# Ternary feed-forward layer: the second layer norm's weight and bias moved from GpSimd to VectorE

## The chip, the cores and the metric

The kernel runs on one core of a Trainium2 chip. The metric is the device time of one execution in microseconds (us); the time before is the median of three runs.

## What is computed

The reference is a two-layer decoder of six sublayers: time mixing, attention over a memory, a ternary feed-forward network, a state-space layer, attention with context, and a mixture of experts. The change touches the third only. Its core, for 4 batches of 512 tokens, 512 features and 2048 inner features:

```
def bitlinear158(x, w, b):
    xq = act_quant(rms_norm(x))
    wq = weight_quant(w)
    return jnp.einsum('bsd,od->bso', xq, wq) + b

h = jax.nn.silu(bitlinear158(x, w1, b1))
h = jax.nn.gelu(h, approximate=False)
h = layer_norm(h, ln_g, ln_b)
return bitlinear158(h, w2, b2)
```

`layer_norm` is (h - mean) / sqrt(var + eps) * ln_g + ln_b over the 2048 inner features. `act_quant` scales each token by 127 over its largest absolute value, rounds and clips. The weights are rounded to -1, 0, 1.

## The kernel before, in words

The six sublayers are six stages, A to F, run one after the other with a barrier between them; the residual goes through DRAM. Stage C, the function `ternary_ffn` (from L590), lies from about 673 to 1192 us of the span. It works on one batch at a time; a batch is 4 row tiles (TT = 4) of 128 tokens, so the wide tensors are `h` and `g`, [128, 4, 2048] in float32.

Per batch b:

- VectorE: `statistics` (L888) and `quantise_rows` (L892) make the first layer norm of the rows `ln.xn` (L123), their largest values (L647), seven tiny operations on 128x4 tiles, the `factors` (L652 to L661), and round to the grid (`to_grid`, L665 and L667, two operations a tile of 128x512).
- ScalarE casts to bf16 (L761), TensorE turns (L822), ScalarE moves (L767), TensorE multiplies by the ternary w1 (L838).
- VectorE takes the result out of PSUM (`first_half`, L914); ScalarE does SiLU and GELU in place (L773, L776); VectorE takes mean and variance (L922, L926) and signals `var2`; ScalarE takes the root (L780) and signals `sd2`.
- VectorE `normalise` (L929): the reciprocal `rstd` (L931), and for each of 4 tiles one `tensor_scalar`, g = (h - mean) * rstd (L935). Tile i of `g` may be overwritten only once ScalarE has cast tile i of the batch before (`second.q_ready`, from L790).
- GpSimd: for each tile, g * ln_g (L732) and g + ln_b (L734), which signals `h_ln`. After the four tiles it waits for the residual rows `x` and adds b2 to them, 4 operations of 128x512 (L737).
- ScalarE squares g (`second.square`, L638), VectorE takes its largest values (`largest`, L938, through L647); both wait for `h_ln`.
- VectorE `quantise` (L942): the seven `factors` and `to_grid` on 4 tiles of 128x2048; ScalarE casts (L790) and moves (L794) around TensorE's turns (L850) and product with w2 (L856).
- VectorE `add` (L947, L951): x += product * scale, after all four b2 additions (`b2_added`). TensorE's L856 of tile i waits for `added` of tile i - 2 (its PSUM bank). SyncE stores x (L711) and loads the next batch's rows (L713).

What sets the order is VectorE's own program, written out by hand. After batch 0's first half it is:

```
normalise(0)
statistics(1)
quantise_rows(1)
with dve.Fori(0, B - 2) as b:
    first_half(b + 1, lambda i: largest(b, i))
    quantise(b)
    normalise(b + 1)
    statistics(b + 2)
    add(b)
    quantise_rows(b + 2)
first_half(B - 1, lambda i: largest(B - 2, i))
quantise(B - 2)
normalise(B - 1)
add(B - 2)
(largest(B - 1, i) for each i, quantise(B - 1), add(B - 1))
```

(own.turn and own.end, which only keep count, are left out.) So `normalise` is called four times: once ahead of the loop, twice in it, once behind it. Only the last call is followed closely by `largest` of the same batch. In the first three, GpSimd's work on `g` lies beside `statistics`, `add` and `quantise_rows` on VectorE.

Of the kernel before, what the change touches and what calls it, by code (L numbers as in the profile page):

```python
# [13 lines left out]
ALU = mybir.AluOpType  # L14
# [11 lines left out]
TT = T // P  # L26
# [563 lines left out]
def ternary_ffn(nc, ps, ident, identb, ones, eps, x_in, x_out, dram):  # L590


    with ExitStack() as ctx:
        st = Stage(nc, ctx, "ff")
# [6 lines left out]
        rows = st.sb("rows", [P, 3, F_IN])  # L601
        b2 = st.sb("b2", [P, H])
        h = st.sb("h", [P, TT, F_IN])
        g = st.sb("g", [P, TT, F_IN])
# [6 lines left out]
        mv = st.sb("mv", [P, TT, 2])  # L611
        pause = st.sb("pause", [P, 1])
        sd, rstd = st.sb("sd", [P, TT]), st.sb("rstd", [P, TT])
# [57 lines left out]
        second = Quantiser(2, F_IN, mean_w[:, 1:2])  # L671
# [10 lines left out]
        h_act = st.sem("h_act")  # L682
        var2 = st.sem("var2")
        sd2 = st.sem("sd2")
        h_norm = st.sem("h_norm")
        h_ln = st.sem("h_ln")
        o_ready, added = st.sem("o_ready"), st.sem("added")
        v_own, g_own = st.sem("v_own"), st.sem("g_own")
        block = st.block()
        HALF = F_IN // 2  # L690

# [3 lines left out]
        @block.sync  # L695
        def _(sp):
            sp.dma_start(ln.xn[:, :, :], rows_of(x_in, 0)).then_inc(ln_in, 16)
            sp.dma_start(raw["w1T"], dram["w1T"].rearrange("(c p) o -> p c o", p=P)).then_inc(w_in[0], 16)
            sp.dma_start(raw["w2T"], dram["w2T"].rearrange("(c p) o -> p c o", p=P)).then_inc(w_in[1], 16)
            sp.dma_start(rows[:, :, :], dram["ffn_rows"].rearrange("(a r) o -> a r o", a=1)  # L700
                         .to_broadcast([P, 3, F_IN])).then_inc(rows_in, 16)
            sp.dma_start(b2[:, :], dram["ffn_b2"].to_broadcast([P, H])).then_inc(rows_in, 16)
            sp.dma_start(x[:, :, :], rows_of(x_in, 0)).then_inc(x_in_s, 16)

            def load_rows(b):
                sp.wait_ge(first.q_ready, 1 + TT * b)
                sp.dma_start(ln.xn[:, :, :], rows_of(x_in, b)).then_inc(ln_in, 16)

            def renew_x(b):
                sp.wait_ge(added, 1 + TT * b + TT)  # L710
                sp.dma_start(rows_of(x_out, b), x[:, :, :]).then_inc(x_out_s, 16)  # L711
                sp.wait_ge(x_out_s, 1 + 16 * b + 16)
                sp.dma_start(x[:, :, :], rows_of(x_in, b + 1)).then_inc(x_in_s, 16)  # L713

            load_rows(1)
            with sp.Fori(0, B - 2) as b:
                load_rows(b + 2)
                renew_x(b)
            renew_x(B - 2)
            sp.wait_ge(added, 1 + TT * B)  # L720
            sp.dma_start(rows_of(x_out, B - 1), x[:, :, :]).then_inc(x_out_s, 16)
            sp.wait_ge(x_out_s, 1 + 16 * B)

        @block.gpsimd
        def _(pool):
            own = Chain(pool, g_own, TT)
            pool.wait_ge(rows_in, 33)
            with pool.Fori(0, B) as b:
                own.turn(b)
                for i in range(TT):  # L730
                    pool.wait_ge(h_norm, 1 + TT * b + i + 1)
                    own.inc(pool.tensor_tensor(g[:, i, :], g[:, i, :], rows[:, 1, :], ALU.mult))  # L732
                    own.wait()
                    pool.tensor_tensor(g[:, i, :], g[:, i, :], rows[:, 2, :], ALU.add).then_inc(h_ln, 1)  # L734
                pool.wait_ge(x_in_s, 1 + 16 * b + 16)
                for i in range(TT):
                    pool.tensor_tensor(x[:, i, :], x[:, i, :], b2[:, :], ALU.add).then_inc(b2_added, 1)  # L737
                own.end()

        @block.scalar  # L740
        def _(act):
# [129 lines left out]

        @block.vector
        def _(dve):
            own = Chain(dve, v_own, 50)

            def ternary_grid(k, n):

# [49 lines left out]
                last.then_inc(var2, 1)  # L927

            def normalise(b):  # L929
                dve.wait_ge(sd2, 1 + b + 1)  # L930
                own.inc(dve.reciprocal(rstd[:, :], sd[:, :]))  # L931
                own.wait()
                for i in range(TT):
                    dve.wait_ge(second.q_ready, 1 + TT * b - TT + i + 1 if not isinstance(b, int) or b else 1)
                    dve.tensor_scalar(g[:, i, :], h[:, i, :], mv[:, i, 0:1], rstd[:, i:i + 1],  # L935
                                      ALU.subtract, ALU.mult).then_inc(h_norm, 1)

            def largest(b, i):  # L938
                dve.wait_ge(h_ln, 1 + TT * b + i + 1)
# [16 lines left out]
            first_half(0, lambda i: ternary_grid(1, "w2T") if i == TT - 1 else None)  # L956
            dve.wait_ge(w_done[1], 2)
# [4 lines that stand above are left out]
                own.turn(b)  # L962
# [6 lines that stand above are left out]
                own.end()  # L969
            own.turn(B - 2)  # L970
# [4 lines that stand above are left out]
            for i in range(TT):  # L975
# [1471 lines left out]
def build(nc, dram, out):  # L2447

    res = nc.dram_tensor("residual", (B * T, H), F32, kind="Internal").ap()
    with ExitStack() as ctx:  # L2450
# [24 lines left out]
        for s in STAGES:  # L2475
            to = out if s == STAGES[-1] else res
            if s == "A":
                time_mix(nc, ps, ident, eps, at, to, dram["tm_cols"],
                         {"r": dram["Wr"], "k": dram["Wk"], "v": dram["Wv"], "o": dram["Wo"]})
            elif s == "B":  # L2480
                memory_attention(nc, ps, ident, eps, at, to, dram["ctx"], dram["ctxT"], dram["mask"])
            elif s == "C":
                ternary_ffn(nc, ps, ident, identb, ones, eps, at, to, dram)
            elif s == "D":
                mamba(nc, ps, ident, eps, at, to, dram)
            elif s == "E":
                context_attention(nc, ps, ident, identb, eps, eps6, at, to, dram)
            elif s == "F":
                experts(nc, ps, ident, ones, eps, at, to, dram)
            at = to  # L2490
# [41 lines left out]
```

## Time and profile before

| | us |
|---|---|
| median of 3 runs | 5652.93 |
| lowest and highest | 5648.96, 5654.13 |
| the profiled execution, its own time | 5648.57 |
| its span | 5646.8 |
| VectorE busy over the span | 2972.5 (53%) |
| GpSimd busy over the span | 1731.2 (31%) |
| TensorE matmuls busy over the span | 4366.9 (77%) |
| stage C, from its first load to the next stage's | 519 |

Busy time is a share of the whole span, and the six stages have different limits. To judge a change in one stage, its own stretch is read: the timeline gives each operation's start and duration, and, in brackets, how long its engine idled before it and which operation released it. A line `x4` merges four instructions in a row; its duration runs from the first start to the last end.

### The profile page before, as it was taken

How to read it: one execution, taken by the hardware profiler on the slowest of the kernel's cores; microseconds unless marked ns; L12 is line 12 of the kernel's file. 1: busy time of each engine (PE TensorE's matmuls, PEld its weight loads, DVE VectorE, ACT ScalarE, POOL GpSimd, SP SyncE). 2: the span in 40 equal slices, each digit the busy share in tenths (PEclk: the TensorE clock that was granted, in tenths of full speed). 3: DMA queues.
4: the chain of work that ended last, by engine and by line, in shares of the span. 5: the costliest groups of instructions: out<-in, count | busy, mean ns of one | idle time of the engine just before them, and what ended most of it. 6: DMA issues, size and time to landing. Idle time of an engine off the chain costs nothing. (4 is left out here: it accounts for less than half of the span.)

```text
span 5646.8 us, 52625 instructions
## 1 busy us (share of the span) xinstructions
PE 4366.9 (77%) x14031; PEld 2225.9 (39%) x14032; DVE 2972.5 (53%) x4283; ACT 1833.4 (32%) x3130; POOL 1731.2 (31%) x1236
## 2 busy tenths in 40 slices
PE   4555623456767778677999999999997579999996
PEld 2222211122322223233554554554554345555553
DVE  7884376638769496674454453453552472222222
ACT  2121244434334342433442452452451002222221
POOL 1110033418559193770000000000000066665663
PEclk8787866788989899898999999999997589999998
DMA  1002400030010200103000001001003018888876
GB/s 53 22 7 84 163 25 23 15 134 10 23 60 0 82 0 23 59 8 118 16 23 22 16 1 38 23 1 38 15 1 108 27 47 197 191 205 204 199 140 156
DMA packets 163481, 363.76 MB, mean 64 GB/s; under 512 B 12016, under 2 KB 47472, under 8 KB 156016
## 3 DMA queue, kind: packets, MB, share of 16 engines
q1 hardware_dynamic: 120304, 261.05, 13.6%
q0 software_dynamic: 43008, 100.69, 9.2%
q8 instruction: 78, 1.28, 0.1%
q14 instruction: 91, 0.75, 0.0%
HBM read 272.57 MB, written 89.13 MB: 64 GB/s over the span
## 5 line engine op out<-in xcount | busy, mean ns | idle before, releaser
L1236 PE MATMUL ps<-mb_ring,ident 128*128 128x512 f32 x1024 | 545.5, 682 | 318.3 <-POOL mb_ring L1125 275.0
L1880 POOL TENSOR_SCALAR rt_at_row<-rt_count,rt_slot_row 128x128 f32<-128x128 f32 x128 | 83.0, 666 | 2035.8 <-DVE rt_entry L2119 2035.1
L1116 POOL TENSOR_TENSOR mb_ring<-mb_u,mb_bcs 128x2048 f32<-128x2048 f32 x128 | 578.0, 4518 | 31.3 <-PE ps L1236 30.6
L2374 PE MATMUL ps<-sp_w_gu,sp_xgT 128*128 x1536 | 530.0, 489 | 1.1 <-ACT sp_xgT L2325 0.8
L1236 PEld LDWEIGHTS ps<-mb_ring,ident 128*128 128x128 f32 x1024 | 210.2, 215 | 651.2 <-POOL mb_ring L1125 300.5
L1176 ACT ACTIVATE ps<-mb_dt,mb_neg_a 128x511 f32<-128x511 f32 x512 | 329.5, 681 | 323.9 <-DVE ps L1273 233.4
L1604 PE MATMUL ps<-ca_pT,ca_v 128*128 128x512 f32 (+3 forms) x1024 | 411.0, 526 | 0.6 <-ACT ca_pT L1501 0.5
L1490 ACT ACTIVATE ca_prob<-ps,ca_ntop,ca_q_scale 128x640 f32<-128x640 f32 (+3 forms) x256 | 267.4, 1044 | 417.5 <-DVE ca_ntop L1691 335.9
L1273 DVE TENSOR_TENSOR_SCAN ps<-ps,mb_ring 128x1024 f32<-128x1024 f32 x160 | 367.4, 2296 | 60.2 <-ACT ps L1176 54.5
L2303 POOL DMA_INDIRECT out_rows<-sp_y,sp_out_idx x192 | 308.1, 1605 | 176.9 <-POOL sp_out_idx L2297 164.1
L2392 PE MATMUL ps<-sp_w_d,sp_hidT 96*128 x768 | 361.3, 593 | 0.0
L2374 PEld LDWEIGHTS ps<-sp_w_gu,sp_xgT 128*128 128x128 f32 x1536 | 278.3, 191 | 156.1 <-issue 4.5
L2424 DVE TENSOR_TENSOR sp_hid<-ps,sp_act_g 128x192 f32<-128x192 f32 x192 | 68.6, 357 | 499.9 <-ACT sp_act_g L2334 499.9
L1687 DVE TENSOR_REDUCE ca_top<-ps 128x1 f32<-128x640 f32 (+3 forms) x256 | 261.2, 1020 | 78.1 <-PE ps L1584 78.0
L2416 DVE TENSOR_SCALAR sp_y<-ps,ex_slot_share 128x512 f32<-128x512 f32 x192 | 144.1, 751 | 258.6 <-PE ps L2392 220.8
L2325 ACT ACTIVATE sp_xgT<-ps 128x512 f32<-128x512 f32 x192 | 114.6, 597 | 469.6 <-PE ps L2363 469.4
L1579 PE MATMUL ps<-ca_kT,ca_qT 128*128 128x512 f32 x512 | 263.2, 596 | 3.0 <-ACT ca_v L1513 2.3
L1567 PE MATMUL ps<-ca_wq,ca_xT 128*128 128x512 f32 x512 | 238.1, 611 | 16.8 <-issue 11.9
L1594 PE MATMUL ps<-ident,ca_prob 128*128 128x128 f32 x1664 | 225.3, 274 | 23.5 <-DVE ca_prob L1700 23.5
L2292 POOL DMA_INDIRECT sp_xg<-xn_rows,sp_idx x192 | 193.6, 1008 | 161.0 <-POOL sp_idx L2288 151.8
L1273 DVE TENSOR_TENSOR_SCAN mb_ring<-ps,mb_ring 128x1024 f32<-128x1024 f32 x96 | 218.6, 2277 | 45.8 <-POOL mb_ring L1116 45.8
L732 POOL TENSOR_TENSOR ff_g<-ff_g,ff_rows 128x2048 f32<-128x2048 f32 x16 | 80.5, 5030 | 523.3 <-DVE ff_g L935 523.3
(390 smaller groups left out, 7755.5 us busy)
## 6 DMA issues: line engine op xcount, KB each, us to landing
sp_w_gu<-in_guT SPq DMA_DIRECT2D x64, 768.0 KB, 6.9
mb_bcs<-bc_rows SPq DMA_DIRECT2D x32, 1024.0 KB, 11.4
sp_w_d<-in_downT SPq DMA_DIRECT2D x64, 384.0 KB, 8.6
mb_ring<-residual SPq DMA_DIRECT2D x8, 1024.0 KB, 5.8
sp_parts<-out_rows SPq DMA_DIRECT2D x8, 1024.0 KB, 7.5
tm_x_rows<-in_x SPq DMA_DIRECT2D x4, 1024.0 KB, 5.2
residual<-tm_x SPq DMA_DIRECT2D x4, 1024.0 KB
ma_ln_xn<-residual SPq DMA_DIRECT2D x4, 1024.0 KB
```

The costliest lines, as they stand in the source:

```text
L1116: pool.tensor_tensor(ring[:, s:s + 2, :, :].rearrange("p s n t -> p (s n) t"), u[:, d % 2, :].rearrange("p (a t) -> p a t", a=1).to_broadc ...
L1176: last = act.activation(da(k)[:, i, 1:], dt[:, d, 1:], ACT.Exp, scale=neg_a[:, d, 2 * j + i:2 * j + i + 1])
L1236: last = pe.matmul(ps[:, d % 2, :], ident, slot(k)[:, i, :], start=(j == 0 and i == 0), stop=(j == PU - 1 and i == 1))
L1273: dve.tensor_tensor_scan(h, da(k).rearrange("p n t -> p (n t)"), db, 0.0, ALU.mult, ALU.add).then_inc(scanned, 1)
L1490: act.activation(prob[:, k % 2, 0:w], ps[:, 2 * (k % 2):2 * (k % 2) + 2, :].rearrange("p a n -> p (a n)")[:, 0:w], ACT.Exp, bias=ntop[:, k ...
L1567: last = pe.matmul(ps[:, j % 4, :], src[:, c, i * P:(i + 1) * P], w, start=(c == 0), stop=(c == HC - 1))
L1579: pe.matmul(ps[:, 2 * (k % 2), :], q, kT[:, h // HG, 0:MEM], start=True, stop=True)
L1604: last = pe.matmul(ps[:, 6 + h % 2, s0:T], v[:, m, h // HG * DH:(h // HG + 1) * DH], pT[h % 2][:, m, s0:T], start=(m == 0), stop=(m == KT ...
L1687: own.inc(dve.tensor_reduce(top[:, k % 2:k % 2 + 1], ps[:, 2 * (k % 2):2 * (k % 2) + 2, :].rearrange("p a n -> p (a n)")[:, 0:w], AX.X, AL ...
L2303: pool.indirect_dma_start(out_rows[s % ACCS], bass.IndirectOffsetOnAxis(ap=out_idx[s][:, 0:1], axis=0), y[s][:, :], None, compute_op=ALU.a ...
L2374: last = pe.matmul(ps[:, 2 + s % 2, 0:2 * FI], xgT[:, s % 2, c, :], w_gu[:, w * HC + c, :], start=(c == 0), stop=(c == HC - 1))
L2392: last = pe.matmul(ps[:, 6 + s % 2, :], hidT[:, s % 2, a, :], w_d[:, w * 2 + a, :], start=(a == 0), stop=(a == 1))
```

## The change

`normalise` no longer uses `tensor_scalar`. As soon as `var2` is there it makes g = (h - mean) * ln_g with one `scalar_tensor_tensor` a tile; after `sd2` and the reciprocal it makes g = g * rstd + ln_b with a second one, which signals `h_ln`. GpSimd's two operations a tile go, with the semaphores `h_norm` and `g_own`. GpSimd keeps only the addition of b2, which now waits only for the row loads.

```diff
         @block.gpsimd
         def _(pool):
-            own = Chain(pool, g_own, TT)
             pool.wait_ge(rows_in, 33)
             with pool.Fori(0, B) as b:
-                own.turn(b)
-                for i in range(TT):
-                    pool.wait_ge(h_norm, 1 + TT * b + i + 1)
-                    own.inc(pool.tensor_tensor(g[:, i, :], g[:, i, :], rows[:, 1, :], ALU.mult))
-                    own.wait()
-                    pool.tensor_tensor(g[:, i, :], g[:, i, :], rows[:, 2, :], ALU.add).then_inc(h_ln, 1)
                 pool.wait_ge(x_in_s, 1 + 16 * b + 16)
                 for i in range(TT):
                     pool.tensor_tensor(x[:, i, :], x[:, i, :], b2[:, :], ALU.add).then_inc(b2_added, 1)
-                own.end()
...
             def normalise(b):
+                dve.wait_ge(var2, 1 + b + 1)
+                for i in range(TT):
+                    dve.wait_ge(second.q_ready, 1 + TT * b - TT + i + 1 if not isinstance(b, int) or b else 1)
+                    own.inc(dve.scalar_tensor_tensor(g[:, i, :], h[:, i, :], mv[:, i, 0:1], rows[:, 1, :],
+                                                     ALU.subtract, ALU.mult))
                 dve.wait_ge(sd2, 1 + b + 1)
                 own.inc(dve.reciprocal(rstd[:, :], sd[:, :]))
                 own.wait()
                 for i in range(TT):
-                    dve.wait_ge(second.q_ready, 1 + TT * b - TT + i + 1 if not isinstance(b, int) or b else 1)
-                    dve.tensor_scalar(g[:, i, :], h[:, i, :], mv[:, i, 0:1], rstd[:, i:i + 1],
-                                      ALU.subtract, ALU.mult).then_inc(h_norm, 1)
+                    dve.scalar_tensor_tensor(g[:, i, :], g[:, i, :], rstd[:, i:i + 1], rows[:, 2, :],
+                                             ALU.mult, ALU.add).then_inc(h_ln, 1)
```

## Rows read from the trace of the kernel before

**Rows 1.** Windows view: stage C; length, busy time of each engine, clock, DMA.
```profile
core 0: us, PE busy (x) PEld busy (x) DVE busy (x) ACT busy (x) POOL busy (x), PEclk, DMA share, GB/s
673.00:1192.00 519.00, 164.74 (x836) 79.20 (x836) 332.48 (x362) 223.83 (x207) 175.77 (x48) 0.65 0.13 47
```
**Rows 2.** Timeline, batch 0's normalise to batch 1's grid: start, duration, operation.
```profile
767.73 0.18 DVE L931 RECIPROCAL ff_rstd<-ff_sd 128x4 f32<-128x4 f32 x1 [0.43 <-ACT ff_sd L780]
767.95 13.47 DVE L935 TENSOR_SCALAR ff_g<-ff_h,ff_mv,ff_rstd 128x2048 f32<-128x2048 f32 x4
...
784.79 15.17 DVE L123 TENSOR_SCALAR ff_ln_xn<-ff_ln_xn,ff_ln_mv,ff_ln_rstd 128x512 f32<-128x512 f32 x4
...
803.34 0.18 DVE L652 RECIPROCAL ff_quant_rms<-ff_quant_rms 128x4 f32<-128x4 f32 x1 [0.88 <-ACT ff_quant_rms L643]
...
808.87 5.28 POOL L737 TENSOR_TENSOR ff_x<-ff_x,ff_b 128x512 f32<-128x512 f32 x4
...
816.18 0.43 DVE L667 TENSOR_SCALAR ff_ln_xn<-ff_ln_xn 128x512 f32<-128x512 f32 x1
```
**Rows 3.** Timeline, batch 0's factors and grid, while GpSimd does nothing.
```profile
716.49 0.17 DVE L652 RECIPROCAL ff_quant_rms<-ff_quant_rms 128x4 f32<-128x4 f32 x1
...
717.62 0.49 DVE L665 TENSOR_SCALAR ff_ln_xn<-ff_ln_xn,ff_quant_f 128x512 f32<-128x512 f32 x1
...
720.71 0.43 DVE L667 TENSOR_SCALAR ff_ln_xn<-ff_ln_xn 128x512 f32<-128x512 f32 x1
```
**Rows 4.** Timeline, first turn of the loop, from TensorE's second product on.
```profile
875.47 6.34 PE L856 MATMUL ps<-ff_tern_w2T,ff_q2T 128*128 128x512 bf16 x16 [1.25 <-ACT ff_q2T L794]
...
892.17 3.58 DVE L935 TENSOR_SCALAR ff_g<-ff_h,ff_mv,ff_rstd 128x2048 f32<-128x2048 f32 x1 [1.86 <-ACT ff_q L790]
...
899.32 6.35 PE L856 MATMUL ps<-ff_tern_w2T,ff_q2T 128*128 128x512 bf16 x16 [10.51 <-DVE ff_x L951]
...
912.69 6.76 DVE L123 TENSOR_SCALAR ff_ln_xn<-ff_ln_xn,ff_ln_mv,ff_ln_rstd 128x512 f32<-128x512 f32 x4
...
922.90 4.92 POOL L737 TENSOR_TENSOR ff_x<-ff_x,ff_b 128x512 f32<-128x512 f32 x4 [4.65 <-DMA ff_x<-residual]
922.92 0.18 DVE L652 RECIPROCAL ff_quant_rms<-ff_quant_rms 128x4 f32<-128x4 f32 x1 [0.98 <-ACT ff_quant_rms L643]
...
930.97 0.43 DVE L667 TENSOR_SCALAR ff_ln_xn<-ff_ln_xn 128x512 f32<-128x512 f32 x1
```
**Rows 5.** Timeline, the same places in the loop's second turn.
```profile
1005.37 4.12 DVE L935 TENSOR_SCALAR ff_g<-ff_h,ff_mv,ff_rstd 128x2048 f32<-128x2048 f32 x1 [1.31 <-ACT ff_q L790]
...
1025.88 7.31 DVE L123 TENSOR_SCALAR ff_ln_xn<-ff_ln_xn,ff_ln_mv,ff_ln_rstd 128x512 f32<-128x512 f32 x4
...
1036.67 0.18 DVE L652 RECIPROCAL ff_quant_rms<-ff_quant_rms 128x4 f32<-128x4 f32 x1 [0.97 <-ACT ff_quant_rms L643]
...
1044.19 0.43 DVE L667 TENSOR_SCALAR ff_ln_xn<-ff_ln_xn 128x512 f32<-128x512 f32 x1
```
**Rows 6.** Timeline, behind the loop: last normalise, add, largest, factors.
```profile
1117.97 4.32 DVE L935 TENSOR_SCALAR ff_g<-ff_h,ff_mv,ff_rstd 128x2048 f32<-128x2048 f32 x1 [1.11 <-ACT ff_q L790]
...
1134.65 0.75 DVE L951 SCALAR_TENSOR_TENSOR ff_x<-ps,ff_quant_c,ff_x 128x512 f32<-128x512 f32 x1 [5.36 <-PE ps L856]
...
1135.32 6.66 DVE L647 TENSOR_REDUCE ff_quant_amax<-ff_g 128x1 f32<-128x2048 f32 x3
...
1145.32 4.93 POOL L737 TENSOR_TENSOR ff_x<-ff_x,ff_b 128x512 f32<-128x512 f32 x4 [0.53 <-DMA ff_x<-residual]
...
1147.19 0.18 DVE L652 RECIPROCAL ff_quant_rms<-ff_quant_rms 128x4 f32<-128x4 f32 x1
...
1150.51 1.29 DVE L665 TENSOR_SCALAR ff_g<-ff_g,ff_quant_f 128x2048 f32<-128x2048 f32 x1
```
**Rows 7.** Groups by form, whole span: busy us, mean ns of one.
```profile
L1307 DVE SCALAR_TENSOR_TENSOR mb_dt<-mb_dt,mb_ring 128x2048 f32<-128x2048 f32 x8 | 18.0, 2288 | 80.8 <-ACT mb_ring L1168 80.8
...
L365 DVE SCALAR_TENSOR_TENSOR tm_mixed_r<-tm_step,tm_col,tm_xT 128x512 f32<-128x512 f32 x16 | 10.9, 740 | 0.0
...
L316 DVE TENSOR_TENSOR tm_ex<-tm_kk,tm_peak 128x512 f32<-128x512 f32 x16 | 11.0, 684 | 0.0
```

More of the change, by code:

```diff
@@ L684, in ternary_ffn @@
         sd2 = st.sem("sd2")
-        h_norm = st.sem("h_norm")
         h_ln = st.sem("h_ln")
         o_ready, added = st.sem("o_ready"), st.sem("added")
-        v_own, g_own = st.sem("v_own"), st.sem("g_own")
+        v_own = st.sem("v_own")
         block = st.block()
@@ L873, in _ @@
         def _(dve):
-            own = Chain(dve, v_own, 50)
+            own = Chain(dve, v_own, 54)
             def ternary_grid(k, n):
```

## The prediction

> **What bounds the kernel now.** The stages run one after the other, so only stage C's length can change. I first read its window: of 519 us VectorE is busy for 332 and GpSimd for 176 [rows 1]; no engine is full, so order and waits decide. Then I read its timeline from one handing-over to the next. The reader is to see two things there.
>
> First, GpSimd's work on `g` is hidden behind other work three times out of four, but it makes VectorE's own work slow. Four TENSOR_SCALAR of 128x512 (L123) take 15.17 us in batch 0 while GpSimd multiplies and adds [rows 2]; one such operation takes 0.49 us when GpSimd is still [rows 3], so four take about 1.91. In the loop's two turns the four take 6.76 and 7.31 us [rows 4, 5]. The seven tiny `factors` and the grid behind them take 13.27 us (803.34 to 816.61) in batch 0 [rows 2] against 4.65 (716.49 to 721.14) with GpSimd still [rows 3]. All this is on the path: the first matmul of the next batch waits for the grid.
>
> Second, in the loop the fourth operation of `normalise` waits for ScalarE's fourth cast [rows 4, 5], and TensorE waits for the `add` that VectorE does behind `normalise`: 10.51 us [rows 4]. A longer `normalise` therefore delays the path at once.
>
> **Price of the new operation.** Two SBUF inputs and 2048 elements with immediate scalar: 2.288 us. A pointer scalar adds 0.056 us at 512 elements (740 against 684) [rows 7]. I take 2.34; ends 2.29 and 2.40 (the adder twice). An operation starts about 0.09 before its forerunner ends (1134.65 + 0.75 against 1135.32 [rows 6]), so four in a row take 3 x 2.25 + 2.34 = 9.1, and the ones with another behind them 9.0.
>
> The page "VectorE: DVE Perf Modes" of the Trainium skill (section "Mode 2×_2P — use both read ports for one tensor") speaks against this change: fp32 can go at double rate only where the second operand is no tensor, which `tensor_scalar` meets and this operation does not. The trace agrees: the 128x2048 TENSOR_SCALAR L665 takes 1.29 us [rows 6] against 2.288 [rows 7]. At that double rate the 23 new operations on the path would be 1.0 us shorter each and the sum below -39 us instead of -15.9; the row decides for the dearer one.
>
> **The sum, part by part.**
>
> *Batch 0's handing-over (once).* The new first pass need not wait for ScalarE's root: it starts at 767.73 - 0.43 = 767.3. Eight operations and the reciprocal (0.2) end at 767.35 + 9.1 + 0.2 + 9.0 = 785.7, where the old four let the next start at 767.95 + 13.47 - 0.09 = 781.3 [rows 2]: +4.4. Then L123 gives back 15.17 - 1.91 = 13.3, and factors and grid 13.27 - 4.65 = 8.6, as GpSimd has nothing left there: batch 0's b2 addition (808.87 in [rows 2]) no longer stands behind `g` and runs once its loads are in, long before. Sum -17.5. The addition then lies near the long reduction L903 and the factors of [rows 3]; reductions are not held up by GpSimd (three at 2.22 each while it works, [rows 6]), so I cost it at nothing, at most 1 if it reaches the factors.
>
> *First turn of the loop.* The fourth first-pass operation cannot start before the cast, 892.17, as now. Behind it stand itself, the reciprocal and the whole second pass: 2.34 + 0.2 + 9.05 = 11.6 us, where 3.58 stood [rows 4], 0.09 of which overlap: +8.1. `statistics`, `add` (with the stores and loads of x queued behind it on SyncE) and TensorE's third product all slip by that. Back come 6.76 - 1.91 = 4.85 on L123 and, on factors and grid, 8.48 (922.92 to 931.40) - 4.65 = 3.8 [rows 3, 4]. That second gain holds only if the b2 addition L737 misses them. It follows the store and load of x, so it slips the whole 8.1, from 922.90 to 931.0; the new grid ends at 931.4 + 8.1 - 8.7 = 930.8. It just misses. Sum -0.6.
>
> *Second turn.* 11.6 - 4.12 + 0.09 = +7.6; back 7.31 - 1.91 = 5.4 and 7.95 (1036.67 to 1044.62) - 4.65 = 3.3 [rows 3, 5]. Sum -1.1.
>
> *Behind the loop.* +11.6 - 4.32 + 0.09 = +7.35. The last add of batch 2 ends at 1134.65 + 0.75 + 7.35 = 1142.75; now GpSimd's last tile is no longer waited for, but the four reductions of `largest` stand behind that add: 3 x 2.22 + 2.28 = 8.9 less the overlap, so factors start at 1151.5 instead of 1147.19: +4.3. The factors took 3.32 beside L737 [rows 6] and take 1.13 with GpSimd still (716.49 to 717.62, [rows 3]): -2.2 since L737 slips to 1145.32 + 7.35 = 1152.7. There it meets the grid's 128x2048 operations: one of its four pieces (4.93 / 4 = 1.2) ahead of the first tile's two operations is the middle, none and two are the ends: 0 to 2.5 us, I take 1.2. Sum +3.3.
>
> The page "SBUF — State Buffer" of the Trainium skill (section "Who interferes with whom") states that VectorE and GpSimd lock their shared port pair for a whole instruction and that the second to come waits in full. By that rule both operations of the first tile would wait for a piece, and the total would be -14.6 instead of -15.9. In batch 0 the four L123 take 3.8 us each [rows 2], which agrees with waits in full.
>
> *TensorE's clock.* TensorE idles some 8 us longer ahead of three of its products. The one behind 10.51 us of idling takes 6.35 us, the one that opens the batch, behind a far longer pause, 6.34 [rows 4]. So I take nothing; bound 1 us each way for each.
>
> Total: -17.5 - 0.6 - 1.1 + 3.3 = -15.9 us. Against the profiled execution's own 5648.57 (span 5646.8) that is 5632.7; this execution lay 4.4 us under the median of the runs, 5652.93, so I forecast 5637.0. A measurement of this kernel can tell about 0.2%, 11.3 us, from no change.
>
> **The rivals.**
>
> 1. *The b2 addition takes the place of the old stall* (within 0.2%). In both turns L737 misses the grid by only 0.2 us. If the x loads come earlier against VectorE or the new operations are dearer, it overlaps the grid, each piece holding an operation for up to 1.2 us. If that eats the 3.8 and 3.3 us in full and the tail takes 2.5 instead of 1.2, the sum is -15.9 + 7.1 + 1.3 = -7.5: 5645.4. For it: this very operation stretches the factors in [rows 4, 5]. Against: it can only touch the grid's last operation or two, about 1 us a turn. 16%.
>
> 2. *The relief does not come* (slower). The price is sure: +4.4, +8.1, +7.6 and +4.3, in all 24.4 us, at `normalise`, where all four second-pass operations stand behind the last cast and TensorE waits behind them. The relief is 21.9 + 8.7 + 8.7 + 1.0 = 40.3. Should VectorE be slow there for another reason than GpSimd's work on `g`, the time would be 5677.3; it is slower than now once less than 24.4 of the 40.3, six tenths, appear. For it: the tiny operations are long only beside L737, which stays. Against: in batch 0, 13.3 us lie in L123, beside nothing but GpSimd's work on `g`. 5%.
>
> The same page and section of the Trainium skill, "SBUF — State Buffer", add that a VectorE operation with two SBUF inputs also waits for a GpSimd operation that reads SBUF. By that rule the new operations could be held up themselves, which is rival 3; no row here shows such a pair.
>
> 3. *The new operations meet GpSimd.* If L737 ran beside them, its four pieces would cost them up to 4.9 us (the length of L737 in [rows 4]) in a batch: 5642 for one such batch, within 0.2%. Against: L737 of batches 1 to 3 follows the add and is over long before the next `normalise`, and batch 0's is free to run from its loads on. 3%.
>
> **How the numbers follow.** My case has 76%. Its own range: the 8 + 5 + 5 + 5 = 23 new operations on the path at 2.29 or 2.40 each, -1.2 to +1.4; tail collision -1.2 to +1.3; one grid operation held in each turn, +2; b2 in batch 0, +1; clock +-3; the median of three runs moves by 2 to 4. Not all together: -8 to +8, 5629 to 5645. Up to rival 1's value and a little above for the runs' own spread: 5629 to 5647. Rival 2 is left out. Faster by over 0.2% means under 5641.6: my case, 0.76, with the luckier part of rival 1, 0.77. Within 0.2%: the rest of rival 1 and rival 3, 0.18. Slower: 0.05.
>
> **What the profile after would show.** Right: L123 at about 1.9 us for four in all batches; the new operations at 2.3 us each; batch 1's first matmul (L838) 17 us earlier; the add's first operation in the turns 7 to 8 us later behind the last cast; factors at 1.1 us; L737 from about the end of the grid on in the turns, and over the grid's start behind the loop; stage C about 503 us long. Wrong: L123 still above 3 us, factors or grid of the turns above 6 us together, operations above 2.5 us, or TensorE's third product much longer than 6.4.

## The result

The changed kernel takes 5637.51 us in the median of 8 runs (5632.05 to 5643.46), the kernel before 5653.15 in 8 runs beside it (5648.04 to 5658.71). The ratio is 0.9973, with a 95% interval of 0.9962 to 0.9984: faster by 15.6 us, where 15.9 were forecast.

The changed kernel's profiled execution took 5643.46 us (span 5641.7), the slowest of its eight, and is only 5.1 us shorter in span than the one before. So stage C is compared by itself, from its first load to the next stage's: 673.82 to 1192.21 before, 675.43 to 1176.47 after, 518.4 against 501.0 us: -17.4. The other stages, whose code is the same, are 12.3 us longer in this execution: 1.6 ahead of stage C, and 2.4, 2.9 and 5.3 in stages D, E and F.

Profile after: in the same windows view as [rows 1], VectorE's 332 us became 321 although it took work over, and GpSimd's 176 became 24.

```profile
core 0: us, PE busy (x) PEld busy (x) DVE busy (x) ACT busy (x) POOL busy (x), PEclk, DMA share, GB/s
675.00:1176.00 501.00, 164.06 (x836) 79.21 (x836) 320.76 (x378) 223.86 (x207) 23.55 (x16) 0.66 0.13 49
```

Timeline of the changed kernel, batch 0's handing-over (answers to [rows 2]). Line numbers move up by 9 from ScalarE's part on; the b2 addition is now L729, the two passes are L924 and L930, `add` is L946.

```profile
712.81 4.93 POOL L729 TENSOR_TENSOR ff_x<-ff_x,ff_b 128x512 f32<-128x512 f32 x4 [270.43 <-DMA ff_x<-residual]
...
768.92 0.30 ACT L771 ACTIVATE ff_sd<-ff_mv,eps 128x4 f32<-128x4 f32 x1 [0.66 <-DVE ff_mv L917]
768.97 9.14 DVE L924 SCALAR_TENSOR_TENSOR ff_g<-ff_h,ff_mv,ff_rows 128x2048 f32<-128x2048 f32 x4
778.03 0.17 DVE L927 RECIPROCAL ff_rstd<-ff_sd 128x4 f32<-128x4 f32 x1
778.23 9.14 DVE L930 SCALAR_TENSOR_TENSOR ff_g<-ff_g,ff_rstd,ff_rows 128x2048 f32<-128x2048 f32 x4
787.29 2.47 DVE L112 BATCH_NORM_STATS2 ff_ln_stats<-ff_ln_xn 128x6 f32<-128x512 f32 x4
...
790.75 1.91 DVE L123 TENSOR_SCALAR ff_ln_xn<-ff_ln_xn,ff_ln_mv,ff_ln_rstd 128x512 f32<-128x512 f32 x4
...
796.04 0.18 DVE L652 RECIPROCAL ff_quant_rms<-ff_quant_rms 128x4 f32<-128x4 f32 x1 [0.88 <-ACT ff_quant_rms L643]
...
800.27 0.43 DVE L667 TENSOR_SCALAR ff_ln_xn<-ff_ln_xn 128x512 f32<-128x512 f32 x1
```

The reader is to see a longer first part and a much shorter rest: four and four new operations of 9.14 us, then L123 in 1.91 us where 15.17 stood, and factors and grid from 796.04 to 800.70, 4.7 us where 13.3 stood. The b2 addition went under the long reduction at 712.8 and ended at 717.74, just ahead of the factors.

The same timeline in the first turn of the loop (answers to [rows 4]):

```profile
874.21 2.35 DVE L924 SCALAR_TENSOR_TENSOR ff_g<-ff_h,ff_mv,ff_rows 128x2048 f32<-128x2048 f32 x1 [3.75 <-ACT ff_q L781]
876.47 0.17 DVE L927 RECIPROCAL ff_rstd<-ff_sd 128x4 f32<-128x4 f32 x1
876.68 9.14 DVE L930 SCALAR_TENSOR_TENSOR ff_g<-ff_g,ff_rstd,ff_rows 128x2048 f32<-128x2048 f32 x4
885.74 2.46 DVE L112 BATCH_NORM_STATS2 ff_ln_stats<-ff_ln_xn 128x6 f32<-128x512 f32 x4
...
889.40 5.40 PE L847 MATMUL ps<-ff_tern_w2T,ff_q2T 128*128 128x512 bf16 x16 [18.55 <-DVE ff_x L946]
...
901.82 1.91 DVE L123 TENSOR_SCALAR ff_ln_xn<-ff_ln_xn,ff_ln_mv,ff_ln_rstd 128x512 f32<-128x512 f32 x4
...
911.43 0.43 DVE L667 TENSOR_SCALAR ff_ln_xn<-ff_ln_xn 128x512 f32<-128x512 f32 x1
...
912.06 4.93 POOL L729 TENSOR_TENSOR ff_x<-ff_x,ff_b 128x512 f32<-128x512 f32 x4 [194.32 <-DMA ff_x<-residual]
```

From the last cast's release (874.21) to `statistics` it is 11.53 us, where it was 3.49; TensorE's third product waits 18.55 us instead of 10.51. The b2 addition misses the grid by 0.2 us (911.86 to 912.06), and in the second turn by 0.18.

And behind the loop (answers to [rows 6]):

```profile
1123.50 8.86 DVE L647 TENSOR_REDUCE ff_quant_amax<-ff_g 128x1 f32<-128x2048 f32 x4
...
1132.27 0.17 DVE L652 RECIPROCAL ff_quant_rms<-ff_quant_rms 128x4 f32<-128x4 f32 x1
...
1133.40 1.29 DVE L665 TENSOR_SCALAR ff_g<-ff_g,ff_quant_f 128x2048 f32<-128x2048 f32 x1
1133.66 8.76 POOL L729 TENSOR_TENSOR ff_x<-ff_x,ff_b 128x512 f32<-128x512 f32 x4 [104.24 <-DMA ff_x<-residual]
1134.72 2.17 DVE L667 TENSOR_SCALAR ff_g<-ff_g 128x2048 f32<-128x2048 f32 x1
1136.81 2.28 DVE L665 TENSOR_SCALAR ff_g<-ff_g,ff_quant_f 128x2048 f32<-128x2048 f32 x1
1136.92 1.91 ACT L781 ACTIVATE ff_q<-ff_g 128x2048 bf16<-128x2048 f32 x1 [9.31 <-DVE ff_g L667]
```

Here the addition does meet the grid. Both sides pay: its four pieces take 8.76 us instead of 4.93, and four grid operations, of which two are shown, 2.2 to 2.3 us instead of 1.2 to 1.3.

### The profile page after: what moved, and what is told of

It reads as the page before. It is cut to its first block and busy times, and to the rows that moved or that the text cites. A ratio compares the mean times of both kernels' runs of the same rounds, so it can differ in the third digit from the quotient of the medians.

```text
span 5641.7 us, 52590 instructions
## 1 busy us (share of the span) xinstructions
PE 4379.4 (78%) x14031; PEld 2230.3 (40%) x14032; DVE 2960.5 (52%) x4299; ACT 1834.3 (33%) x3130; POOL 1579.8 (28%) x1204
## 5 line engine op out<-in xcount | busy, mean ns | idle before, releaser
L2320 ACT ACTIVATE sp_xgT<-ps 128x512 f32<-128x512 f32 x192 | 114.7, 597 | 470.3 <-PE ps L2358 470.1
L1589 PEld LDWEIGHTS ps<-ident,ca_prob 128*128 128x128 f32 x1664 | 195.7, 142 | 112.5 <-issue 83.9
```

The source lines that it names most:

```text
L1589: last = pe.transpose(ps[:, 4 + half, a * P:(a + 1) * P], prob[:, k % 2, m * P:(m + 1) * P], ident)
```

## The experiments

Theory: stage C was held up by GpSimd's work on `g`, which stretched VectorE's operations; the change buys its silence with VectorE time on the path. Main rival: the relief comes from something else, such as the order of the work. "Stage C" is measured as above; the kernels that ran once are read by their stage.

**1. GpSimd's work on g left out, nothing in its place.**

```diff
-                for i in range(TT):
-                    pool.wait_ge(h_norm, 1 + TT * b + i + 1)
-                    own.inc(pool.tensor_tensor(g[:, i, :], g[:, i, :], rows[:, 1, :], ALU.mult))
-                    own.wait()
-                    pool.tensor_tensor(g[:, i, :], g[:, i, :], rows[:, 2, :], ALU.add).then_inc(h_ln, 1)
...
-                                      ALU.subtract, ALU.mult).then_inc(h_norm, 1)
+                                      ALU.subtract, ALU.mult).then_inc(h_ln, 1)
```

> The kernel before with GpSimd's two operations on g left out: the second layer norm lacks its weight and bias, and nothing takes their place on VectorE. Stage C (from its first load to the next stage's) is 518.4 us in the kernel before and 501.0 in the changed one. My theory (GpSimd's work on g holds VectorE up): each 128x512 TENSOR_SCALAR of L123 takes 0.5 us in all batches, L935 1.3 us, the path shortens by 30.5 us at batch 0's handing-over, 10.9 and 11.5 in the two turns and 7 behind the loop, stage C 458 us (450 to 466). Rival (VectorE is slow there for another reason): L123 in batch 0 stays above 3 us each and stage C above 490; only what waited for GpSimd's last tile goes.

Measured: stage C 460.1 us (674.84 to 1134.93). The four places named in the expectation are shorter by 30.2, 11.7, 10.7 and 5.6 us. The sixteen L935 (L926 here) take 1.34 us in the mean instead of 2.99, and L123 of batch 0 is this:

```profile
777.49 1.91 DVE L123 TENSOR_SCALAR ff_ln_xn<-ff_ln_xn,ff_ln_mv,ff_ln_rstd 128x512 f32<-128x512 f32 x4
```

Within the expected 450 to 466, and 30 us from the rival. GpSimd's two operations, which the kernel before hid behind other work three times out of four, cost it 58 us, the wait for its last tile behind the loop included. The change saves 17 of these.

**2. The changed kernel with GpSimd busy again, on a tile that nobody reads.**

```diff
...
+                for i in range(TT):
+                    pool.wait_ge(h_ln, 1 + TT * b + i + 1)
+                    own.inc(pool.tensor_tensor(junk[:, :], junk[:, :], rows[:, 1, :], ALU.mult))
+                    own.wait()
+                    own.inc(pool.tensor_tensor(junk[:, :], junk[:, :], rows[:, 2, :], ALU.add))
+                    own.wait()
                 pool.wait_ge(x_in_s, 1 + 16 * b + 16)
...
```

> The changed kernel, with GpSimd doing the same multiply and add as before, on a tile of its own that nobody reads, started by each h_ln and ahead of the b2 addition. No result waits for it except through the b2 addition behind it. My theory: L123 of batch 0 goes back from 0.48 us each to above 3, factors and grid are stretched again, and stage C goes from 501 to at least 541 us; if two-input operations of VectorE are held up by GpSimd too, the second pass stretches from 2.35 us each to above 5 and the stage reaches 560 to 590. Rival (relief from something else than GpSimd's silence): stage C stays within 5 us of 501.

Measured: stage C 589.5 us (674.95 to 1264.48), the upper end. Its timeline at batch 0's handing-over:

```profile
777.81 17.61 DVE L942 SCALAR_TENSOR_TENSOR ff_g<-ff_g,ff_rstd,ff_rows 128x2048 f32<-128x2048 f32 x4
780.25 6.53 POOL L734 TENSOR_TENSOR ff_junk<-ff_junk,ff_rows 128x2048 f32<-128x2048 f32 x1 [103.49 <-DVE ff_g L942]
786.86 6.42 POOL L736 TENSOR_TENSOR ff_junk<-ff_junk,ff_rows 128x2048 f32<-128x2048 f32 x1
...
798.81 15.17 DVE L123 TENSOR_SCALAR ff_ln_xn<-ff_ln_xn,ff_ln_mv,ff_ln_rstd 128x512 f32<-128x512 f32 x4
...
814.02 2.46 DVE L647 TENSOR_REDUCE ff_quant_amax<-ff_ln_xn 128x1 f32<-128x512 f32 x4
...
818.72 4.25 DVE L659 TENSOR_SCALAR ff_quant_c<-ff_quant_step,ff_mean_w 128x4 f32<-128x4 f32 x1
```

L123 takes 15.17 us again, to the hundredth what [rows 2] have, with no data passing between the engines: the cause is that GpSimd works, not what it delivers. The second pass took 17.61 us instead of 9.14, while its first operation, which no GpSimd work meets, let GpSimd start 2.4 us in. So operations with two SBUF inputs are held up as well, and the reductions are not (2.46 us). The page "SBUF — State Buffer" of the Trainium skill, section "Who interferes with whom", states both, the two-input case against a GpSimd operation that reads SBUF; this trace agrees with it. The 128x4 operation of 4.25 us shows that a small operation is held up as well. Whether work of GpSimd's that only writes SBUF would hold up both kinds of operation was not measured.

**3. The second pass at double rate, its bias left out.**

```diff
-                    dve.scalar_tensor_tensor(g[:, i, :], g[:, i, :], rstd[:, i:i + 1], rows[:, 2, :],
-                                             ALU.mult, ALU.add).then_inc(h_ln, 1)
+                    dve.tensor_scalar(g[:, i, :], g[:, i, :], rstd[:, i:i + 1], None, ALU.mult).then_inc(h_ln, 1)
```

> The changed kernel with the second pass as a tensor_scalar, g * rstd, so that the second layer norm's bias is left out. It prices the new operations on the path. My theory (all four second-pass operations lie on the path in each of the four places): each falls from 2.35 to 1.28 us, four by 4.2, stage C by 17 from 501.0 to 484 (481 to 487). Rival (in the loop and behind it the longer normalise is covered by TensorE's or ScalarE's waits): only batch 0's handing-over shortens, stage C 497.

Measured: stage C 487.6 us (676.73 to 1164.35), 13.4 less instead of 17, just beside the expected range; the rival's 497 is far. Four take 4.87 us instead of 9.14, 4.3 less:

```profile
874.78 4.87 DVE L930 TENSOR_SCALAR ff_g<-ff_g,ff_rstd 128x2048 f32<-128x2048 f32 x4
```

From one turning of the grid by TensorE (L813) to the next, the places shorten by 4.1, 2.9 and 3.4 us, and the rest by about 3. In the first turn, from TensorE's turning of the third tile (L841) to the third product is 15.7 us instead of 19.6, so 3.9 are gained at the place itself and 0.9 lost at TensorE's products around it. All four places pay; the size was over-estimated by what TensorE's clock did meanwhile.

**4. Each tile's two operations together.** In batches 1 to 3 the root is there long before, so nothing forces two passes.

```diff
+            def normalise(b):
+                dve.wait_ge(sd2, 1 + b + 1)
+                own.inc(dve.reciprocal(rstd[:, :], sd[:, :]))
+                for i in range(TT):
+                    dve.wait_ge(second.q_ready, 1 + TT * b - TT + i + 1)
+                    own.inc(dve.scalar_tensor_tensor(g[:, i, :], h[:, i, :], mv[:, i, 0:1], rows[:, 1, :],
+                                                     ALU.subtract, ALU.mult))
+                    own.wait()
+                    dve.scalar_tensor_tensor(g[:, i, :], g[:, i, :], rstd[:, i:i + 1], rows[:, 2, :],
+                                             ALU.mult, ALU.add).then_inc(h_ln, 1)
...
```

> The changed kernel, but in batches 1 to 3, where the root is there long before, each tile gets its second operation right behind its first, so that only two operations instead of five and the reciprocal stand behind the last cast. Batch 0 keeps the two passes. My theory: statistics and add start 6.9 us earlier in each turn and behind the loop, stage C 501.0 - 20 = 481 us, the kernel 20 us (0.36%) faster than the changed one, ratio to the kernel before 0.9937. Rival (the waits between the two operations of a tile cost what is won, or the add waits for TensorE anyway): stage C 496 or more, ratio 0.997.

Measured: 5616.62 us in the median of 5 runs against 5650.53, ratio 0.9936 (0.9923 to 0.9950); stage C 480.5 us (674.37 to 1154.84). Both numbers as the theory has them. In the first turn:

```profile
873.09 2.35 DVE L938 SCALAR_TENSOR_TENSOR ff_g<-ff_h,ff_mv,ff_rows 128x2048 f32<-128x2048 f32 x1
875.48 2.35 DVE L941 SCALAR_TENSOR_TENSOR ff_g<-ff_g,ff_rstd,ff_rows 128x2048 f32<-128x2048 f32 x1
877.75 2.47 DVE L112 BATCH_NORM_STATS2 ff_ln_stats<-ff_ln_xn 128x6 f32<-128x512 f32 x4
...
881.79 5.04 PE L847 MATMUL ps<-ff_tern_w2T,ff_q2T 128*128 128x512 bf16 x15 [12.06 <-DVE ff_x L957]
```

The other six operations now lie in VectorE's waits for the casts, and 4.66 us stand before `statistics` instead of 11.53. Here as in some lines below, the record of the first of the 16 matmuls is missing, hence `x15`.

**5. The first two adds moved into normalise as well.**

```diff
...
-                normalise(b + 1)
+                normalise(b + 1, lambda i: add(b, [i - 1]) if i in (1, 2) else None)
                 statistics(b + 2)
-                add(b)
+                add(b, [2, 3])
...
```

> The tile-wise kernel with one more thing moved: the add of tile 0 stands behind tile 1 of normalise, that of tile 1 behind tile 2, in the two turns and behind the loop, so that TensorE's third product no longer waits for the whole of normalise and statistics. In the tile-wise kernel the third product starts 12 us after the second was ready to be followed. My theory (the slip of the add behind normalise is what was left of the change's cost): the third product starts as soon as its operand has been moved, 9 to 12 us earlier in each of three places; VectorE then ends normalise and statistics beside TensorE; stage C from 480 to about 450 us (445 to 458), ratio to the kernel before 0.988. Rival (VectorE's own work behind the last cast, or ScalarE's casts, bind next): the third product starts early, but the fourth and the last add move by less than 4 us, stage C 470 or more, ratio 0.992.

Measured: 5583.71 us against 5650.58, ratio 0.9878 (0.9862 to 0.9895), 67 us faster than the kernel before and, with experiment 8, the fastest version of all; stage C 450.3 us (675.18 to 1125.47). The third product now waits for its operand alone:

```profile
872.46 3.40 PE L847 MATMUL ps<-ff_tern_w2T,ff_q2T 128*128 128x512 bf16 x15 [1.81 <-ACT ff_q2T L785]
```

That these 15 matmuls take 3.40 us, where the same 15 took 5.04 in experiment 4, is a gain that the expectation had not counted: TensorE idled 1.81 us before them, not 12.06.

**6. The same order in the kernel before.** The same edit of the order, with GpSimd's work on `g` kept.

> The kernel before, GpSimd's two operations on g included, with only the adds of tiles 0 and 1 moved into normalise, behind tiles 1 and 2. It asks whether GpSimd's work on g, and not the order alone, holds the stage up. My theory: TensorE's third product starts about 9 us earlier in the turns, but L123 then begins earlier under the same work of GpSimd and is stretched to 12 to 16 us for four; behind the loop the factors still wait for GpSimd's last tile. So stage C gains only 4 to 10 us, 508 to 514 instead of 518.4, ratio 0.999, far above the 450 us of the changed kernel with the same order. Rival (the order alone makes the gain, GpSimd's silence adds only the 17 us of the change itself): stage C about 488, ratio 0.995.

Measured: 5646.48 us against 5652.49, ratio 0.9990 (0.9981 to 1.0000); stage C 511.7 us (676.28 to 1187.95). In the first turn:

```profile
890.62 3.63 PE L856 MATMUL ps<-ff_tern_w2T,ff_q2T 128*128 128x512 bf16 x16 [1.58 <-ACT ff_q2T L794]
...
901.26 18.55 DVE L123 TENSOR_SCALAR ff_ln_xn<-ff_ln_xn,ff_ln_mv,ff_ln_rstd 128x512 f32<-128x512 f32 x4
...
919.49 5.11 POOL L737 TENSOR_TENSOR ff_x<-ff_x,ff_b 128x512 f32<-128x512 f32 x4
```

The product starts early, and L123, counted from the turning of the grid, begins 14.0 us earlier than in the kernel before. But it takes 18.55 us instead of 6.76 [rows 4], more than the expected 12 to 16, until GpSimd's last piece of `g` ends at 919.5, and gives 11.8 of the 14.0 back. With GpSimd silent this move of the adds saves 30 us of the stage (experiment 4 to 5); with GpSimd at work, 7. Most of what the order is worth comes only once GpSimd is silent.

**7 and 8. The last b2 addition held back** until the second tile of the last grid is rounded: in the changed kernel, and in that of experiment 5.

```diff
-            with pool.Fori(0, B) as b:
...
+            with pool.Fori(0, B - 1) as b:
+                add_b2(b)
+            pool.wait_ge(second.clipped, 1 + TT * (B - 1) + 2)
+            add_b2(B - 1)
```

> The changed kernel with only that b2 addition held back, nothing else. My theory: the first 128x2048 pair of the last grid takes 2.6 us from start to start of the next instead of 3.4, the first cast stands 3.5 - 0.9 = 2.6 us behind the grid's start, and the second is no longer pushed; stage C 1.4 us shorter, 499.6. Rival (the stretched operations of the last grid had slack): stage C stays at 501.0 although they are short.

> The same with the last batch's b2 addition held back on GpSimd until the second tile of the last grid is rounded, so that it does not meet the first two tiles. My theory: the first tile's operations take 1.3 and 1.2 us again, ScalarE's first cast comes 0.9 us earlier and its second 0.4 more, stage C 1.4 us shorter than without, which the totals can't tell but the trace can. Rival (the held-back addition now delays the last adds): the first L951-like add waits for GpSimd and the end is later than without.

Measured: stage C 500.6 us (675.50 to 1176.11) against 501.0, and 449.8 (675.66 to 1125.50) against 450.3. In time, experiment 8 had 5584.03 us, ratio 0.9879 (0.9863 to 0.9895), the same as experiment 5; experiment 7's single run of 5628.95 can't tell. The mechanism is there in both: the first cast comes 0.94 us earlier after ScalarE's idling (8.37 instead of 9.31 us).

```profile
1134.83 1.23 DVE L667 TENSOR_SCALAR ff_g<-ff_g 128x2048 f32<-128x2048 f32 x1
1135.97 1.28 DVE L665 TENSOR_SCALAR ff_g<-ff_g,ff_quant_f 128x2048 f32<-128x2048 f32 x1
1136.09 1.91 ACT L787 ACTIVATE ff_q<-ff_g 128x2048 bf16<-128x2048 f32 x1 [8.37 <-DVE ff_g L667]
```

But the stage gains 0.4 us, not 1.4. TensorE's first product then takes 5.89 us instead of 5.43 (5.48 instead of 5.02 in experiment 8) and gives half back, and the rest of the stretching had slack, as the rival has it: the second cast waits for TensorE. The other rival shows a wait too, 1.23 us of the first `add` for GpSimd, but TensorE's later products still follow their operands alone, so it costs nothing.

## Why the prediction was right, point by point

By the milestones of the forecast (ScalarE's root or TensorE's turning of the grid, to the next; behind the loop to the last store):

| place | before, us | after, us | forecast | measured |
|---|---|---|---|---|
| batch 0's handing-over | 50.0 | 32.5 | -17.5 | -17.5 |
| first turn | 114.7 | 111.1 | -0.6 | -3.6 |
| second turn | 113.2 | 112.5 | -1.1 | -0.8 |
| behind the loop | 136.9 | 141.5 | +3.3 | +4.6 |
| sum | | | -15.9 | -17.3 |

- *Price of the new operation*: 2.35 us, four in 9.14; forecast 2.34 and 9.1.
- *Relief*: L123 fell to 1.91 us, and factors and grid together to 4.7, as told. Experiments 1 and 2 show its cause from both sides; rival 2, no relief, falls with them.
- *Slip behind the last cast*: +8.04 us in the first turn (11.53 against 3.49), forecast +8.1; behind the loop +7.28, forecast +7.35. Experiment 4 confirms its place: 6.9 us back in each of three.
- *The b2 addition*: missed the grid by 0.2 us in both turns, as forecast; rival 1 did not come, but no more than 0.2 us kept it away. Behind the loop it met the grid and held the first tile by 0.94 us, forecast 1.2, of 0 to 2.5. Its first two pieces, one by one:

```profile
1133.66 2.14 POOL L729 TENSOR_TENSOR ff_x<-ff_x,ff_b 128x512 f32<-128x512 f32 x1 [104.24 <-DMA ff_x<-residual]
1135.77 2.24 POOL L729 TENSOR_TENSOR ff_x<-ff_x,ff_b 128x512 f32<-128x512 f32 x1
```

  The prediction let both operations of the first tile wait for a piece if the second to come waits in full, worth 2.5 us. The waits in full are there, but the first of them was GpSimd's: L665 had begun 0.26 us before the first piece, which took 2.14 us instead of 1.2 and ended at 1135.80, 1.1 us behind L665's end at 1134.69. L667, issued at 1134.72, ended at 1136.89, 1.1 us after that piece. So only one operation of the tile waited.
- *Rival 3* did not happen, because nothing met; experiment 2 shows that the mechanism is real (17.61 us).
- *The step that missed* is TensorE's clock, costed at nothing and bounded at 1 us for each of three products. The first turn gained 3.0 us through it: the first 32 matmuls of its first layer took 8.61 us instead of 9.97, the first product 5.64 instead of 6.34, and the third 5.40 instead of 6.35, although TensorE idled 8 us longer ahead of it. The granted clock in these three stretches was 0.82, 0.63 and 0.66 of full speed, where it had been 0.70, 0.56 and 0.56. For the first layer:

```profile
820.49 9.97 PE L838 MATMUL ps<-ff_tern_w1T,ff_q1T 128*128 128x512 bf16 x32 [1.25 <-ACT ff_q1T L767]
820.49:830.46 9.97, 9.97 (x32) 3.75 (x32) 4.69 (x4) 3.08 (x2) 0.00 (x0) 0.70 0.17 67
```

```profile
804.58 8.61 PE L829 MATMUL ps<-ff_tern_w1T,ff_q1T 128*128 128x512 bf16 x32 [1.25 <-ACT ff_q1T L758]
804.58:813.19 8.61, 8.61 (x32) 3.44 (x32) 4.70 (x4) 3.08 (x2) 0.00 (x0) 0.82 0.19 74
```

  (The kernel before, then the changed one, each first in the timeline and then in the windows view, whose columns are those of [rows 1]; the same work behind the same last wait.) In the stretch behind the loop the clock cost 1.7 us: 9.44 against 8.63, 6.24 against 5.83, and 5.43 against 4.98 for the last batch's first product. That is more than the 1.3 us by which this place missed its forecast; the other terms there were 0.4 us better than told. The forecast looked for the clock only where the idling grew. But most of the change came at work whose last wait was the same. Ahead of the first turn's layer TensorE had idled 70.8 us before and 53.3 after the change; yet in experiment 6 the same 32 matmuls took 8.40 us with again 70.8 us of idling ahead, so the length of the idling alone does not decide it. What does decide it stays open.

That the total of 15.6 us comes so near to 15.9 is partly luck: the first turn's 3.0 us too many and the 1.3 too few behind the loop offset each other in part, and the interval of the ratio allows 9 to 21 us.

## What to carry to other kernels

An engine whose work is hidden may still cost: read how long the *same* operation of its neighbour takes with it at work and with it still, before calling it free. Here 15.17 against 1.91 us for four small operations was the largest single part of the case for a change that puts slower operations on the busier engine. And when work moves in front of a signal, ask what stands behind the last wait: two operations a tile in place of two passes gave 20 us more, and letting the adds through another 30.

## What the runs showed of the hardware that was not expected

- VectorE and GpSimd stretch each other symmetrically: where the b2 addition met the last grid, GpSimd's 4.93 us became 8.76, and VectorE's grid operations went from 1.23 and 1.28 us to 2.17 and 2.28, twice each.
- An operation on 128x4 elements took 4.25 us instead of 0.20 beside a GpSimd operation of 4.5 us, in [rows 2]'s stretch as in experiment 2.
- The sixteen matmuls of 128x512 of the first product with w2 took, in batches 0 to 2, between 5.5 and 6.5 us in these traces, though TensorE's pause ahead of their tile's turning was 32.1 to 32.4 us each time. Behind the usual wait of 1.58 us sixteen took 3.63 us. In the kernel before, the granted clock was 0.56 in a stretch of 6.34 us, mostly at the lower of its two levels (1.2 of 2.4 GHz), and 1.00 in one of 3.63. A pause of 18.55 us (5.40 and 5.58 us behind it) cost no more than one of 10.51 (6.35).
